# A transformer block on one core: TensorE's loop in half steps, values in halves, and v and turned x in the banks of the shifted scores

**Trace summary.** One profiled execution on the slowest core, in us unless ns is written; L12 is line 12 of the kernel. 1 busy time (PEld: TensorE's weight loads), 2 busy tenths in 40 slices (PEclk: granted clock), 3 DMA queues, 4 the chain that ended last, 5 costly groups with the idle time before them and its releaser, 6 DMA issues.

```text
span 364.9 us, 8801 instructions
## 1 busy us (share of the span) xinstructions
PE 323.4 (89%) x2937; PEld 200.3 (55%) x2937; DVE 279.1 (76%) x473; ACT 232.0 (64%) x454; POOL 174.0 (48%) x277
## 2 busy tenths in 40 slices
PE   2765789999999999999999998787999999999995
PEld 2641344545455455555555454334488888888883
DVE  3869899889888898898899888982745776677452
ACT  3250577777786877887777877777736454655442
POOL 4578194684774865855955944423030331133100
PEclk9985699999999999999999999999999999999999
DMA  6963143414414325225234233000000000000000
GB/s 171 297 141 92 36 153 96 109 46 111 101 45 119 75 55 129 65 65 122 56 84 117 58 90 96 7 2 10 0 3 19 9 29 29 29 0 29 30 31 29
DMA packets 39677, 25.38 MB, mean 70 GB/s; under 512 B 4048, under 2 KB 39264, under 8 KB 39520
## 3 DMA queue, kind: packets, MB, share of 16 engines
q1 hardware_dynamic: 39200, 24.73, 26.4%
q10 hardware_dynamic: 448, 0.27, 0.4%
HBM read 5.06 MB, written 2.11 MB: 20 GB/s over the span
## 4 chain that ended last, share of the span: by engine, by line
PE 62%; DVE 17%; issue 10%; ACT 6%; DMA 2%; SPq 1%; ACTq 1%; DVEq 1%; POOL 0%; POOLq 0%
PE OT L1109 11%; PE S L1219 8%; PE S L1220 8%; DVE NMAX L771 8%; PE S L1079 7%; PE P L1042 4%; PE P L1139 3%; PE S L1209 2%; PE P L1228 2%; PE P L1054 2%; ACT HT L516 2%; PE P L1229 2%; PE S L1210 2%; PE S L1067 2%; PE P L1129 2%
## 5 line engine op out<-in xcount | busy, mean ns | idle before, releaser
L771 DVE TENSOR_REDUCE NMAX<-S 128x4 f32<-128x1024 f32 x128 | 154.9, 1222 | 23.8 <-PE S L1067 20.7
L543 ACT ACTIVATE PT<-S 128x512 f32<-128x512 f32 x256 | 139.6, 601 | 27.4 <-PE S L1079 27.3
L1079 PE MATMUL S<-ST 64*128 64x256 bf16 x512 | 82.0, 275 | 6.5 <-ACT PT L543 4.5
L1067 PE MATMUL S<-ST 64*128 64x256 bf16 x512 | 80.2, 282 | 8.0 <-DVE NMAX L771 7.9
L1109 PE MATMUL OT<-PT,VS 128*32 128x256 f32 x1024 | 68.5, 385 | 0.0
L884 DVE SCALAR_TENSOR_TENSOR LO<-S,HI 128x512 fp32r<-128x512 f32 x64 | 41.6, 687 | 32.5 <-ACT HI L601 31.8
L1079 PEld LDWEIGHTS S<-ST 64*128 64x128 bf16 x512 | 34.5, 94 | 42.3 <-ACT PT L543 28.8
L601 ACT ACTIVATE HI<-S 128x512 fp32r<-128x512 f32 x60 | 32.9, 606 | 35.5 <-PE S L1220 35.5
L1219 PE MATMUL S<-HI,W 128*128 128x512 f32 x128 | 51.5, 402 | 0.0
L1220 PE MATMUL S<-LO,W 128*128 128x512 f32 x128 | 50.4, 394 | 0.0
L453 POOL TENSOR_TENSOR FHLO<-FH,FHHI 128x512 fp32r<-128x512 f32 x8 | 10.3, 1288 | 66.7 <-DVE FHHI L866 66.7
(11 more groups left out here) (122 smaller groups left out, 465.3 us busy)
## 6 DMA issues: line engine op xcount, KB each, us to landing
ST<-QKP SPq DMA_DIRECT2D x94, 128.0 KB, 2.5
SWAPPED<-TURNED SPq DMA_DIRECT2D x52, 64.0 KB, 2.0
out<-OUT SPq DMA_DIRECT2D x8, 256.0 KB, 2.1
X<-in_x SPq DMA_DIRECT2D x1, 1024.0 KB, 8.5
ST<-MROW SPq DMA_DIRECT2D x16, 64.0 KB, 2.0
GA<-gate_rows SPq DMA_DIRECT2D x1, 1024.0 KB, 4.3
ST<-NOROW SPq DMA_DIRECT2D x12, 64.0 KB, 2.1
ROPE<-in_rope SPq DMA_DIRECT2D x1, 512.0 KB, 5.0
```

The lines of the kernel that those rows point to most:

```text
L543: act.activation(PT[:, h % (2 * QUAD), :, :], S2[h % 2][:, :, :], ACT.Exp).then_inc(exp_ready, 1)
L771: dve.tensor_reduce(NMAX[:, b.pair, :, :, j].rearrange("p t a -> p a t"), S1[j % 2][:, :, :, :], AX.X, ALU.max, negate=True).then_inc(max_ ...
L1067: ins = pe.matmul(S1[j % 2][:, a, t, :], rows[:, 0, t * LANES:(t + 1) * LANES], rows[:, 1, :], start=True, stop=True)
L1079: ins = pe.matmul(S2[h % 2][:, t, :], rows[:, 1, t * LANES:(t + 1) * LANES], rows[:, 0, :], start=True, stop=True)
```

**Starting point.**

| what | value |
| --- | --- |
| runs | 366.09, 366.23, 372.25 us |
| profiled execution | 366.72 us, span 364.9 us |
| granted TensorE clock, mean of the span | 0.974 of full speed |
| TensorE matmul busy | 323.4 us (89%), 2937 instructions |
| VectorE busy | 279.1 us (76%) |
| ScalarE busy | 232.0 us (64%) |
| GpSimd busy | 174.0 us (48%) |
| chain that ended last, shares | TensorE 62%, VectorE 17%, issue 10%, ScalarE 6% |
| VectorE's maxima from the scores | 128 of 1222 ns |
| ScalarE's exponentials | 256 of 601 ns |
| blocks of values | 1024 matmuls, 68.5 us of the busy time |

**Computes.**

```python
h = _layernorm(x) * (1 + ca) + sa
q, k, v = (h @ w_q.T, h @ w_k.T, h @ w_v.T)        # heads: 16 x 8
q, k = _apply_rope(q, cos, sin), _apply_rope(k, cos, sin)
att = softmax(einsum('bqhd,bkhd->bhqk', q, k) / sqrt(8))
y = einsum('bhqk,bkhd->bqhd', att, v)
x = x + ga * (y @ w_o.T)
h = _layernorm(x) * (1 + cb) + sb
h = relu(s0 * concat([h, -h]) @ W0) * 2            # 256 -> 512
h = relu(s1 * h @ W1) * 2                          # 512 -> 512
x = x + gb * (s2 * h @ W2)                         # 512 -> 128
```

**Change tried.** TensorE's iteration goes in sixteen half steps, one per head: the shifted scores of one head, the scores for the maxima of one, and one other piece of work. A block of values is split by tile into two halves in two successive half steps, and q and k are projected in two. `project_v` writes a bank of S2 instead of P after the shifted scores of head 4, and `turn_x` the other bank after those of head 12; the heads that follow shift to the other bank each time, and where a bank was skipped its next writer waits for one exponential more or for the copy of v or x. P keeps q and k, turned y, y turned back, the turned maxima and the projected output. VectorE's statistics run five batches ahead instead of four, at steps 4 and 5 instead of 1 and 2. The loop covers batches 2 to 9 instead of 1 to 8, and `signs` moves to a later batch.

```diff
-PE_AT = dict(qk=0, values=(3, 5, 7), last_values=1, turn_y=2, turn_y_back=3, v=4, turn_max=5, out=6, turn_x=7, gates=3)
-ACT_AT = dict(copy_ot1=1, copy_yt=3, copy_v=4, copy_ot0=5, copy_mt=5, modulate=7, f_mod=7)
-DVE_AT = dict(turn=0, statistics=1, y=2, add=6)
+V_AT, X_AT = 4, 12
+PE_AT = dict(qk=(0, 1), last_values=2, turn_y=5, gates=5, values=(6, 9, 14), turn_y_back=8, turn_max=11, out=13,
+             f_turn=15, f_blocks=(8, 9, 11, 13))
+ACT_AT = dict(copy_ot1=3, copy_gates=7, copy_yt=9, copy_ot0=10, copy_mt=11, f_mod=15)
+DVE_AT = dict(turn=0, statistics=4, y=2, add=6, f_blocks=(4, 4, 5, 6))
...
+        def shifted_bank(b, h):
+            prep, ahead = b.plus(PROLOGUE), b.plus(FIRST_X)
+            if not prep.exists():
+                h += 1
+            elif h > V_AT:
+                h += 1 + (ahead.exists() and h > X_AT)
+            return S2[h % 2]
...
 # turn_x: the bank is free
-                    wait(pe, x1_ready, b.count(1, -4))
+                    wait(pe, exp_ready, b.count(HEADS, X_AT - FIRST_X * HEADS))
 # project_q
+                wait(pe, hT_ready, b.count(1, 1))
+                wait(pe, x1_ready, b.count(1, -4))
 # project_v
-                    wait(pe, yT_copied, b.count(1, -PROLOGUE))
+                    wait(pe, exp_ready, b.count(HEADS, V_AT - PROLOGUE * HEADS))
 # shifted_scores
-                wait(pe, exp_ready, b.count(HEADS, h - 1))
+                if prep.exists() and h == V_AT + 2:
+                    wait(pe, v_copied, prep.count(1, 1))
+                elif ahead.exists() and h == X_AT + 2:
+                    wait(pe, hT_ready, ahead.count(1, 1))
+                elif (prep.exists() and h == V_AT + 1) or (ahead.exists() and h == X_AT + 1):
+                    wait(pe, exp_ready, b.count(HEADS, h))
+                else:
+                    wait(pe, exp_ready, b.count(HEADS, h - 1))
 # weigh_values(b, quad, t): one tile at a time
-                for t in range(TILES):
-                    for c in range(QUAD):
+                for c in range(QUAD):
...
 # TensorE's iteration
-                for s in range(STEPS):
+                for h in range(HEADS):
+                    s, a = h // 2, 1 - h % 2
-                    shifted_scores(b, 2 * s)
+                    shifted_scores(b, h)
                     if m.exists():
-                        scores_for_max(m, j, 1)
-                    shifted_scores(b, 2 * s + 1)
-                    if m.exists():
-                        scores_for_max(m, j, 0)
+                        scores_for_max(m, j, a)
+                        if h == PE_AT["qk"][0]:
+                            project_q(prep)
+                        if h == PE_AT["qk"][1]:
+                            project_k(prep)
+                        if h == V_AT:
+                            project_v(prep)
+                    if ahead.exists() and h == X_AT:
+                        turn_x(ahead)
...
+                    for quad, first in enumerate(PE_AT["values"]):
+                        if 0 <= h - first < TILES:
+                            weigh_values(b, quad, h - first)
 # VectorE's iteration
-                tail, prep, ahead = b.plus(-1), b.plus(3), b.plus(4)
+                tail, prep, ahead = b.plus(-1), b.plus(3), b.plus(5)
-                    if ahead.exists() and s == DVE_AT["statistics"] + 1:
-                        aggregate(ahead)
...
+                    if ahead.exists() and s == DVE_AT["statistics"] + 1:
+                        aggregate(ahead)
```

More of the change, by code:

```diff
@@ L28 @@
 FIRST_X = 4
-PE_AT = dict(qk=0, values=(3, 5, 7), last_values=1, turn_y=2, turn_y_back=3, v=4, turn_max=5, out=6, turn_x=7, gates=3)
-ACT_AT = dict(copy_ot1=1, copy_yt=3, copy_v=4, copy_ot0=5, copy_mt=5, modulate=7, f_mod=7)
-DVE_AT = dict(turn=0, statistics=1, y=2, add=6)
-FIRST_AT = dict(blocks=(4, 4, 5, 6))
+LOOPED = (2, 10)
+V_AT, X_AT = 4, 12
[3 more added lines that the diff above has]
+DVE_AT = dict(turn=0, statistics=4, y=2, add=6, f_blocks=(4, 4, 5, 6))
 class Batch:
@@ L219, in projection_bank, with values_bank, x_bank @@
             return START[which] if b.early() else P
+        def values_bank(b):
+            return START["v"] if b.early() else S2_BANKS[1]
+        def x_bank(b):
+            return P if b.known is not None and b.known < FIRST_X else S2_BANKS[0]
+        def shifted_bank(b, h):
[5 more added lines that the diff above has]
+            return S2[h % 2]
         def turned_bank(g):
@@ L320, in _ @@
             sp.wait_ge(norow_set, 1)
-            iteration(Batch(0, 0))
+            for b in range(LOOPED[0]):
+                iteration(Batch(0, b))
             with sp.Fori(0, 2) as turn:
                 for j in range(RING):
-                    iteration(Batch(turn, 1 + j))
-            for b in range(9, BATCHES):
+                    iteration(Batch(turn, LOOPED[0] + j))
+            for b in range(LOOPED[1], BATCHES):
                 iteration(Batch(0, b))
@@ L478, in _ @@
             pool.wait_ge(ga_loaded, 16)
+            for b in range(1, LOOPED[0]):
+                iteration(Batch(0, b))
             with pool.Fori(0, 2) as turn:
                 for j in range(RING):
-                    iteration(Batch(turn, 1 + j))
-            for b in range(9, 14):
+                    iteration(Batch(turn, LOOPED[0] + j))
+            for b in range(LOOPED[1], 14):
                 iteration(Batch(0, b))
@@ L515, in modulate @@
                     act.wait_ge(mod_step, 2)
-                act.activation(HT[:, :], P[:, 0:SEQ], ACT.Identity, bias=col(MOD, 0, b),
+                act.activation(HT[:, :], x_bank(b)[:, 0:SEQ], ACT.Identity, bias=col(MOD, 0, b),
                                scale=col(MOD, 1, b)).then_inc(hT_ready, 1)
@@ L535, in copy_v @@
                 act.activation(VS[b.slot][:, :, :, 0:HEAD_DIM],
-                               projection_bank(b, "v")[:, 0:SEQ].rearrange("p (t h d) -> p t h d", t=TILES, h=HEADS),
+                               values_bank(b)[:, 0:SEQ].rearrange("p (t h d) -> p t h d", t=TILES, h=HEADS),
                                ACT.Copy).then_inc(v_copied, 1)
@@ L542, in exps @@
                     wait(act, pv_ready, b.count(4, h // QUAD - 1))
-                act.activation(PT[:, h % (2 * QUAD), :, :], S2[h % 2][:, :, :], ACT.Exp).then_inc(exp_ready, 1)
+                act.activation(PT[:, h % (2 * QUAD), :, :], shifted_bank(b, h)[:, :, :], ACT.Exp).then_inc(exp_ready, 1)
             def copy_ot(b, half):
@@ L564, in iteration @@
                 tail, following, prep, ahead = b.plus(-1), b.plus(1), b.plus(3), b.plus(4)
-                for s in range(STEPS):
-                    exps(b, 2 * s)
-                    exps(b, 2 * s + 1)
+                for h in range(HEADS):
+                    exps(b, h)
                     if tail.exists():
-                        if s == ACT_AT["copy_ot1"]:
+                        if h == ACT_AT["copy_ot1"]:
                             copy_ot(tail, 1)
-                        if s == ACT_AT["copy_yt"]:
+                        if h == ACT_AT["copy_yt"]:
                             copy_yt(tail)
-                    elif s == ACT_AT["copy_yt"]:
+                    elif h == ACT_AT["copy_gates"]:
                         copy_gates()
-                    if prep.exists() and s == ACT_AT["copy_v"]:
+                    if prep.exists() and h == V_AT:
                         copy_v(prep)
-                    if s == ACT_AT["copy_ot0"]:
+                    if h == ACT_AT["copy_ot0"]:
                         copy_ot(b, 0)
-                    if following.exists() and s == ACT_AT["copy_mt"]:
+                    if following.exists() and h == ACT_AT["copy_mt"]:
                         copy_mt(following)
-                    if ahead.exists() and s == ACT_AT["modulate"]:
+                    if ahead.exists() and h == X_AT:
                         modulate(ahead)
-                    if b.known == BATCHES - 2 and s == ACT_AT["f_mod"]:
+                    if b.known == BATCHES - 2 and h == ACT_AT["f_mod"]:
                         f_mod(0)
@@ L685, in statistics @@
             def statistics(b):
-                if b.known is not None and b.known < 4:
+                if b.known is not None and b.known < 5:
                     dve.wait_ge(x_loaded[x_chunk(b.known)], 16)
@@ L808, in iteration @@
                             add_attention(tail)
+                    if ahead.exists() and s == DVE_AT["statistics"] + 1:
+                        aggregate(ahead)
                     if b.known == 0 and s == 1:
                         gates()
-                    if b.known == 0 and s == 4:
+                    if b.known == BATCHES - 3 and s == 0:
                         signs()
@@ L832, in iteration @@
                         for f in range(BLOCKS):
-                            if s == FIRST_AT["blocks"][f]:
+                            if s == DVE_AT["f_blocks"][f]:
                                 high(0, 0, f)
@@ L1020, in turn_x @@
```

(105 more changed lines are left out.)

**Effect.** Change in run time: +5.8%.

The kernel after takes 387.31 us (median of 4 runs, 386.44 to 391.18) against 367.09 us of the kernel before in the same comparison: 1.0579 times as long, 95% interval 1.0516 to 1.0641. Some executions of a kernel are slower at a lower granted clock (372 to 374 us at 0.953 to 0.965 for the kernel before), and every ratio here is taken over the faster ones. The profiled span is 385.6 us against 364.9 us.

What follows compares the result with a forecast made beforehand. No engine was held full; the coupling through bank P was the price. Per batch 1.4 - 0.8 - 0.3 = 0.3 us, over 14 batches about 4 us, gave 362 us, 8 times in 10 between 352 and 370 us.

Steps and rivals of the forecast that it cites:

- the turns between kinds of work: TensorE's scores ahead of other work: sixteen groups of four instead of eight of eight add about 0.8 us a batch.
- The old waits: TensorE's waits for the normalised y, HT and the copied maxima, some 1.4 us a batch, should nearly all vanish.
- The new waits: At v and turned x in the score banks, next scores wait for the exponential just started: perhaps 0.3 us a batch.
- The other side: Waits for exponentials grow by 0.8 us a batch through ScalarE's copies: about 373 us; slower by over 2% had 0.11.

**Why the prediction was wrong.**

The forecast was 362 us, between 352 and 370, with 0.59 for no change of over 2%. The kernel takes 387.31 us, 1.0579 times the kernel before (1.0516 to 1.0641). The sum had three terms for a batch: 1.4 us of waits removed, 0.8 us of additional turns, 0.3 us of new waits. The first came out in size, though in part by luck; the other two were less than half of what they are.

**The main cause: the turns between kinds of work, put at 0.8 us a batch, cost 1.7 us.** With the half steps and split pieces alone, and v and turned x left in bank P, the kernel before becomes 1.0464 times as long. With the values put back into whole blocks the kernel after comes from 1.0579 down to 1.0212, and with all splits taken out to 1.0089. The prediction read the right rows (0.54 us for eight scores, 0.32 us for four) and saw the 0.1 us that each additional group of scores costs on the way into other work. Its sum has no term for the way back: by it half a block of values costs half of 1.00 us, and it measures 0.57 us; q and k apart cost the 1.07 us that they take in a row, and they measure 0.63 us each. Over four blocks and q and k this makes 0.75 of the 0.9 us that were missing. Every split pays at both ends, and the trace of before had a hint of it: from start to the next scores two matmuls of turned x took 0.37 us (152.12 to 152.49) and four of v 0.65 us (146.31 to 146.96), so some 0.09 us of each piece does not shrink with its matmuls.

A border is a place at which TensorE changes between 64-row scores, values with 32 columns and full matmuls (128 rows, 128 columns). The table counts the borders of one batch of each kernel, at a granted clock of 1.00, and takes the waits off its time, that is, what a step from one piece of work to the next takes longer than the same pair takes elsewhere. In whole steps the scores of two heads stand together and values, q and k are unsplit.

| kernel | borders | us a batch | waits | work |
| --- | --- | --- | --- | --- |
| after in whole steps, v and turned x still in the banks of scores | 17 | 14.56 | 2.25 | 12.3 |
| before | 19 | 14.12 | 1.46 | 12.7 |
| after with whole values | 24 | 14.76 | 1.42 | 13.3 |
| before in half steps, v and turned x still in P (profile of a run of 389.12 us) | 29 | 15.41 | 1.48 | 13.9 |
| after | 32 | 15.43 | 1.10 | 14.3 |

From the first row to the last that is 2.0 us for 15 borders, 0.13 us each. What is paid for is the change in how TensorE's rows and columns are divided, not the change of work: with the scores of a half step as two matmuls of 128 rows, one after the other, in place of two of 64 rows side by side, at equal streaming time and in the same order (both compute only part of the scores), the kernel after went from 384.98 to 362.87 us. There a group of scores and q take 0.23 and 0.43 us from start to start, in place of 0.32 and 0.63, while half blocks of values keep 0.57 us; a batch has 16 borders in place of 32 and 2.1 us less work, again 0.13 us for each. The Trainium skill states this as a property under "Key Properties" of "TensorEngine Tiling (Array Packing)": changing the tiling mode, and not just the tile, drains TensorE. The trace agrees that a change costs time, with about 0.1 us into and 0.2 us out of q; the drain itself is not to be seen in it.

**The old waits, put at 1.4 us a batch, are 1.46 us, but only 0.9 us of that where they were expected.** The forecast counted the waits for the normalised y, for the modulated x (HT) and for the copied maxima. Two of its three rows are idle time of the weight loads, not of the matmuls. In the kernel before the gaps of the matmuls at these three are 0.2, 0.3 and 0.4 us a batch, 0.9 together:

```profile
142.62 1.09 PE L1123 MATMUL P<-PICK,OTS 128*128 128x128 f32 x8 [0.17 <-ACT OTS L548]
...
149.90 0.68 PE L1139 MATMUL P<-WOG,YT 128*128 128x128 f32 x4 [0.32 <-ACT MROW L561]
...
153.34 0.70 PE L1042 MATMUL P<-HT,WQ 128*128 128x256 f32 x2 [0.24 <-ACT HT L516]
```

The other 0.5 us are waits for the copy of the weighed values (OTS, 0.24 us) and for exponentials between the scores (0.30 us). All of them are gone in the kernel after, the last two without having been in the sum.

**The new waits, put at 0.3 us a batch, are 1.1 us.** Where v and turned x stand between the scores, one bank is left for them. The lines of the kernel after:

```profile
142.75 0.28 PE L1109 MATMUL S<-ST 64*128 64x256 bf16 x1
...
143.48 0.44 PE L1047 MATMUL S<-EYE,XH 128*128 128x128 f32 x2 [0.33 <-ACT PT L565]
144.25 0.28 PE L1109 MATMUL S<-ST 64*128 64x256 bf16 x1 [0.33 <-ACT PT L565]
...
151.05 0.71 PE L1076 MATMUL S<-WV,HT 128*128 128x128 f32 x4
152.00 0.28 PE L1109 MATMUL S<-ST 64*128 64x256 bf16 x1 [0.24 <-ACT PT L565]
```

From start to start the step after v is 0.95 us in place of 0.65, that ahead of turned x 0.73 in place of 0.33, and that after it 0.77 in place of 0.37. Each time TensorE waits for ScalarE, whose copies and earlier exponentials come first. So the move out of bank P exchanged 1.46 us of waits for 1.1 us. In whole steps it even came to 2.25 us, and that kernel is no faster than the one before (370.16 us, 1.0089).

**Put together:** 1.7 us more work less 0.36 us fewer waits is 1.3 us a batch, and the trace shows 15.43 against 14.12 us. Over the 15 batches between the first and the last turn of y back this made 18.5 of the 20.7 us. Of the 2.2 us ahead of the first one, what belongs to the half steps of the first batches and what to the granted clock (a mean of 0.73 between 30 and 62 us, 0.81 before) was not separated.

**The other side named a wait that did grow, but it is not what made the loss.** The forecast's way to a slower kernel, 373 us, was waits for exponentials that grow by 0.8 us a batch. They did grow by about that, from 0.30 to 1.1 us, at v and turned x. But the waits together fell by 0.36 us, and the loss came from the borders. Nor had ScalarE become the fuller engine: its own waits for scores grew from 27.3 to 62.4 us.

**The statistics five batches ahead** were held to bring GpSimd slack only. They were not run alone. In the kernel after GpSimd no longer waits for them but for the maxima (61.8 us between 60 and 220 us), and it has 0% of the chain that ended last in both kernels.

**What to carry to other kernels.**

Before work is split finer for the sake of smoother interleaving, count the borders between matmuls that divide the array differently, and price each at both ends, from the start of one piece to the start of the next but one; here thirteen more borders at 0.13 us ate more than all the waits of a batch were worth (1.7 against 1.46 us). Put pieces that divide the array alike next to each other, and split where the division does not change. A bank taken from a pair of two in turn is not free either: its price is a wait for the reader of the other one, here 1.1 us a batch.

**What the runs showed of the hardware that was not expected.**

Between bf16 scores of 128 rows and fp32 matmuls of 128 rows and 128 columns a change of work costs nothing that the timeline shows: 0.43 us from q to the next scores, against 0.63 us where the scores have 64 rows. Matmuls of 64 rows on opposite halves of the rows run side by side: the four of a half step of the kernel after start in pairs (at 141.31, 141.32, 141.43 and 141.44 us) and so take the streaming time of two. But each border between them and other work, at 0.1 to 0.2 us, gave some of that back. TensorE's busy share (90% of the span in the kernel after, 89% before) hardly shows this: the time at the borders counts as busy, 346.4 us in place of 323.4 for the same matmuls.
